# Shared FFN of a recurrent layer: down product with split weights stationary, split activations moving by 512, result transposed back once per batch

### Which function is being tuned?

```python
xn = _layernorm(x, axis=-1)
s = _L0_attn_ref(xn, norm_w, w_q, w_k, w_v, w_out, scorer_w, scorer_b)
# in _L0_ffn_ref, besides 8 routed experts:
shared = jax.nn.silu(x @ sg) * (x @ su) @ sd        # sg, su: 128 x 1024, sd: 1024 x 128
return shared + SCALE * routed.reshape(b, s, h)
# outside:
g = _silu(ffn)
x = x + s * g
```

### What does the change do?

The down weights are split once into high and low fp32r parts (ScalarE and GpSimd; the space is that of the attention's `wq2`). The activations of each slice are split too: ScalarE writes the high part, VectorE subtracts for the low part. Each slice's down product is then three matmuls with the weights stationary and 512 tokens moving, so that the result has features on the partitions; once per batch ScalarE copies it to SBUF, TensorE transposes it in four blocks and ScalarE saves it. The down product of a slice runs two slices behind gate and up (one before). Normalising the rows and scaling the turned rows move from VectorE to ScalarE, and the low part of the turned rows from VectorE to GpSimd (but for the first batch).

```diff
+            shift = [sb(f"shift{i}", [P, W]) for i in range(2)]
+            dT = late[:, 0, 0:S]
+            wsd2 = wq2
+            def act_parts(j):
+                return (wk2, wv2)[j % 4 // 2][:, :, (j % 2) * S:(j % 2 + 1) * S]
...
 # GpSimd
+                def turned_low(c):
+                    pool.wait_ge(xnT_high, c + 1)
+                    pool.tensor_tensor(xnT2[c % 2][:, 1, :], xnT[:], xnT2[c % 2][:, 0, :], ALU.subtract)\
+                        .then_inc(xnT_low, 1)
...
+                pool.wait_ge(wsd_high, 1)
+                pool.tensor_tensor(wsd2[:, 1, :], wsd[:].rearrange("p j d -> p (j d)"), wsd2[:, 0, :], ALU.subtract)\
+                    .then_inc(wsd_low, 1)
...
                     scatter(c, (0, 1))
+                    if c < B - 1:
+                        turned_low(c + 1)
...
 # VectorE
+                    dve.scalar_tensor_tensor(shift[i][:], mv[i][:, :, 0], -1.0, rstd[i][:], ALU.mult, ALU.mult)\
+                        .then_inc(shift_ready, 1)
...
-                def ln_d(c, i):
-                    for w in range(W):
-                        t = dve.tensor_scalar(xn_all[:, c, w, :], xn_all[:, c, w, :], mv[i][:, w, 0:1],
-                                              rstd[i][:, w:w + 1], ALU.subtract, ALU.mult)
-                    t.then_inc(xn_ready, 1)
...
-                def save_scaled(c):
-                    dve.wait_ge(th_done, c + 1)
-                    dve.tensor_scalar(hT_all[:, c, :], tx[1][:], normw[:, 0:1], None, ALU.mult).then_inc(hT_saved, 1)
...
 # VectorE, silu_up(b, j)
-                    wait(dve, dn_done, n - 1)
+                    wait(dve, act_low, n - 1)
                     dve.tensor_tensor(acts[:, j % 2, :], sil[:, j % 2, :], up[j % 2][:], ALU.mult)\
                         .then_inc(act_ready, 1)
+                    if not (isinstance(n, int) and n == 0):
+                        act_low_part(n - 1, (j - 1) % SB)
+
+                def act_low_part(n, j):
+                    dve.wait_ge(act_high, n + 1)
+                    dve.tensor_tensor(act_parts(j)[:, 1, :], acts[:, j % 2, :], act_parts(j)[:, 0, :], ALU.subtract)\
+                        .then_inc(act_low, 1)
...
 # ScalarE
+                def normed_rows(c, i):
+                    act.wait_ge(shift_ready, c + 1)
+                    for w in range(W):
+                        t = act.activation(xn_all[:, c, w, :], xn_all[:, c, w, :], ACT.Identity,
+                                           bias=shift[i][:, w:w + 1], scale=rstd[i][:, w:w + 1])
+                    t.then_inc(xn_ready, 1)
+
+                def save_scaled(c):
+                    act.wait_ge(th_done, c + 1)
+                    act.activation(hT_all[:, c, :], tx[1][:], ACT.Copy, scale=normw[:, 0:1]).then_inc(hT_saved, 1)
+
+                def act_high_part(n, j):
+                    act.wait_ge(act_ready, n + 1)
+                    wait(act, dn_done, n - 3)
+                    act.activation(act_parts(j)[:, 0, :], acts[:, j % 2, :], ACT.Copy).then_inc(act_high, 1)
+
+                def save_down(b):
+                    act.wait_ge(dn_done, b * SB + SB)
+                    wait(act, sh_done, b * 1)
+                    act.activation(dT, down[:], ACT.Copy).then_inc(dT_saved, 1)
+
                 def save_shared(b):
-                    act.wait_ge(dn_done, b * SB + SB)
-                    act.activation(ffn_all[:, b, :, :].rearrange("p w d -> p (w d)"), down[:], ACT.Copy)\
+                    act.wait_ge(sh_done, b + 1)
+                    act.activation(ffn_all[:, b, :, :].rearrange("p w d -> p (w d)"), tx[1][:], ACT.Copy)\
                         .then_inc(ffn_saved, 1)
...
 # TensorE, down_part(b, j)
-                    pe.wait_ge(act_ready, b * SB + j + 1)
+                    pe.wait_ge(act_low, b * SB + j + 1)
...
+                    w2, a2 = [wsd2[:, k, j * D:(j + 1) * D] for k in range(2)], act_parts(j)
+                    pe.matmul(down[:], w2[0], a2[:, 0, :], start=(j == 0), stop=False, skip_group_check=True)
+                    pe.matmul(down[:], w2[1], a2[:, 0, :], start=False, stop=False, skip_group_check=True)
+                    pe.matmul(down[:], w2[0], a2[:, 1, :], start=False, stop=(j == SB - 1), skip_group_check=True)\
+                        .then_inc(dn_done, 1)
+
+                def turn_shared(b):
+                    pe.wait_ge(dT_saved, b + 1)
+                    pe.wait_ge(hT_saved, min(b + 2, B))
                     for w in range(W):
-                        t = pe.matmul(down[:, w * D:(w + 1) * D], acts[:, j % 2, w * P:(w + 1) * P], wsd[:, j, :],
-                                      start=(j == 0 and w == 0), stop=(j == SB - 1), skip_group_check=True)
-                    t.then_inc(dn_done, 1)
+                        t = pe.transpose(tx[1][:, w * D:(w + 1) * D], dT[:, w * P:(w + 1) * P], ident[:])
+                    t.then_inc(sh_done, 1)
...
 # TensorE, body
-                        if j >= 1:
-                            down_part(b, j - 1)
+                        if j >= 2:
+                            down_part(b, j - 2)
                         elif not first:
-                            down_part(b - 1, SB - 1)
+                            down_part(b - 1, SB - 2 + j)
+                        if j == 3 and not first:
+                            turn_shared(b - 1)
```

More of the change, by code:

```diff
@@ L219, in stage1 @@
             lnac, lnbc, lncc, rtc, pc = sem("lnac"), sem("lnbc"), sem("lncc"), sem("rtc"), sem("pc")
+            act_high, act_low = sem("act_high"), sem("act_low")
+            wsd_high, wsd_low = sem("wsd_high"), sem("wsd_low")
+            shift_ready, dT_saved, sh_done = sem("shift_ready"), sem("dT_saved"), sem("sh_done")
+            shift = [sb(f"shift{i}", [P, W]) for i in range(2)]
[3 more added lines that the diff above has]
+                return (wk2, wv2)[j % 4 // 2][:, :, (j % 2) * S:(j % 2 + 1) * S]
             block = s1.enter_context(nc.Block())
@@ L342, in _ @@
                 root_guess(2)
+                turned_low(1)
                 norm_guesses(2)
@@ L371, in ln_a @@
                         dve.wait_ge(x_loaded[c], (DMA, DMA, (B - 2) * DMA)[c])
+                    wait(dve, xn_ready, c - 1)
                     for w in range(W):
@@ L487, in body @@
                 def body(b, i, first=False, last=False):
+                    more = not (isinstance(b, int) and b >= B - 2)
                     silu_up(b, 0)
@@ L492, in body @@
                     else:
-                        if not last:
-                            ln_d(b + 1, 1 - i)
                         route_c(b)
-                    more = not (isinstance(b, int) and b >= B - 2)
                     silu_up(b, 1)
                     if first:
-                        ln_d(b + 1, 1 - i)
+                        ln_c(b + 1, 1 - i)
                         route_b(b)
@@ L506, in body @@
                     if first:
-                        ln_c(b + 1, 1 - i)
                         ln_a(b + 2, i)
@@ L511, in body @@
                         route_c(b)
-                    if not last:
-                        turned_low(b + 1, 1 - i)
                     silu_up(b, 4)
@@ L516, in body @@
                         route_d(b)
-                        save_scaled(b)
                     if more:
@@ L530, in body @@
                     silu_up(b, 7)
-                    if not last:
-                        save_scaled(b + 1)
                 assert SB == 8
@@ L537, in _ @@
                 ln_b(0, 0)
-                ln_d(0, 0)
                 ln_a(1, 1)
@@ L547, in _ @@
                 in_turn(dve, body)
+                act_low_part(B * SB - 1, SB - 1)
                 for i in range(2):
@@ L584, in body @@
                             high_parts(1)
-                        if j == 0 and not first:
-                            save_shared(b - 1)
+                        if not (first and j == 0):
+                            act_high_part(n - 1, (j - 1) % SB)
+                        if j == (1 if first else 0) and not last:
+                            normed_rows(b + 1, 1 - i)
+                        if j == 1 and not first:
+                            save_down(b - 1)
                         if j == 2 and not last:
                             turned(b + 1, 1 - i)
+                        if j == 4:
+                            if first:
+                                save_scaled(b)
+                            else:
+                                save_shared(b - 1)
+                        if j == 7 and not last:
+                            save_scaled(b + 1)
                 for f in range(2):
@@ L593, in _ @@
                     act.dma_start(wsu[:, cols], su[:, cols]).then_inc(wu_loaded[f], DMA)
+                normed_rows(0, 0)
                 high_parts(0)
+                act.wait_ge(small_loaded, 4 * DMA)
                 turned(0, 0)
+                act.wait_ge(wsd_loaded[0], DMA)
```

(20 more changed lines are left out.)

### What did one profiled run look like?

How to read it: one execution, slowest core, us unless ns; L and a number is a source line. 1 busy time by engine, 2 the same in 40 slices (tenths; PEclk the granted TensorE clock), 3 DMA queues, 4 the chain that set the end, 5 groups by cost and what they waited for, 6 DMA issues and landing times.

```text
span 784.3 us, 19343 instructions
## 1 busy us (share of the span) xinstructions
PE 739.3 (94%) x6062; PEld 637.5 (81%) x6062; DVE 523.6 (67%) x2109; ACT 442.0 (56%) x1467; POOL 430.4 (55%) x539
## 2 busy tenths in 40 slices
PE   3999999997999998999999999999999999999996
PEld 2888888987999986888877877877877877878875
DVE  5977777654444634767587587587587587587674
ACT  3233332324343423888587587587587587587583
POOL 4485555545233500676476476476476476476472
PEclk9999999999999999999999999999999999999999
DMA  9910000012233301000001000001001001000001
GB/s 266 274 42 26 28 24 24 31 31 91 75 102 119 104 18 31 12 18 2 11 19 29 10 17 28 10 17 28 10 17 28 10 17 28 10 17 28 11 19 41
DMA packets 43786, 33.88 MB, mean 43 GB/s; under 512 B 3904, under 2 KB 38720, under 8 KB 43712
## 3 DMA queue, kind: packets, MB, share of 16 engines
q1 hardware_dynamic: 39040, 23.60, 10.4%
q0 software_dynamic: 4096, 8.40, 3.8%
q10 hardware_dynamic: 576, 1.05, 0.5%
HBM read 20.98 MB, written 12.06 MB: 42 GB/s over the span
## 4 chain that ended last, share of the span: by engine, by line
PE 42%; DVE 7%; ACT 6%; issue 5%; POOL 0%; DVEq 0%; POOLq 0%; ACTq 0%
PE bank L1165 8%; PE bank L1226 7%; PE bank L1215 6%; PE bank L1183 5%; PE bank L150 5%; ACT ex L1458 4%; PE bank L151 4%; PE bank L152 4%; PE bank L1193 2%; DVE sm L1316 2%; ACT pT L1476 2%; DVE qT L1334 1%; DVE kT L1336 1%; DVE vv L1339 1%; DVE late L1352 1%
## 5 line engine op out<-in xcount | busy, mean ns | idle before, releaser
L1458 ACT ACTIVATE ex<-sm,nmx 128x160 f32<-128x160 f32 x512 | 211.3, 419 | 12.5 <-DVE nmx L1316 12.4
L1540 POOL TENSOR_TENSOR prob<-ex,rec 128x512 f32<-128x512 f32 x128 | 133.4, 1042 | 149.8 <-DVE rec L1325 147.7
L1316 DVE CUSTOM_DVE_ANT_0 sm<-bank,maskb 128x160 f32<-128x160 f32 x512 | 132.5, 319 | 22.8 <-issue 12.4
L1476 ACT ACTIVATE pT<-bank 128x512 f32<-128x512 f32 x128 | 69.6, 589 | 104.2 <-PE bank L1215 104.2
L582 ACT ACTIVATE sil<-bank 128x512 f32<-128x512 f32 x64 | 38.3, 598 | 108.4 <-PE bank L152 108.2
L1458 ACT ACTIVATION_READ_ACCUMULATOR ex<-sm,nmx 128x1 f32 x512 | 98.0, 191 | 0.0
L1165 PE MATMUL bank<-kT,qT 64*128 64x160 f32 x1024 | 88.7, 310 | 1.3 <-DVE nmx L1316 1.3
L1165 PEld LDWEIGHTS bank<-kT,qT 64*128 64x128 f32 x1024 | 72.8, 186 | 11.5 <-issue 5.3
L316 POOL DMA_INDIRECT xg_dram<-xn_all,dest_all x64 | 65.2, 1018 | 29.9 <-issue 16.8
L620 PEld LDWEIGHTS bank<-wsd,acts 128*128 128x128 f32 x512 | 66.5, 191 | 10.2 <-DVE acts L477 5.4
L1549 POOL DMA_INDIRECT g_st<-eo_dram,gd x64 | 62.6, 978 | 21.0 <-issue 13.3
(11 more groups left out here) (217 smaller groups left out, 1719.9 us busy)
## 6 DMA issues: line engine op xcount, KB each, us to landing
xg_dram<-zeros SPq DMA_DIRECT2D x1, 2560.0 KB, 11.8
xgr<-xg_dram SPq DMA_DIRECT2D x8, 320.0 KB, 3.6
eo_dram<-late SPq DMA_DIRECT2D x8, 320.0 KB, 2.8
xn_all<-in_L_attn_x SPq DMA_DIRECT2D x8, 256.0 KB, 5.3
wge<-in_L_ffn_rg SPq DMA_DIRECT2D x8, 256.0 KB, 3.7
wue<-in_L_ffn_ru SPq DMA_DIRECT2D x8, 256.0 KB, 3.8
wde<-in_L_ffn_rd SPq DMA_DIRECT2D x8, 256.0 KB, 2.9
x_fin<-in_L_attn_x SPq DMA_DIRECT2D x8, 256.0 KB, 2.8
```

The source lines that it names most:

```text
L1316: t = dve.tensor_tensor_reduce(out=sm[w % 2][:, c0 + c, :], in0=o[:, c * KEYS:(c + 1) * KEYS], in1=maskb[:, w, :], scale=-1.0, scalar=BIG, ...
L1458: t = act.activation(ex[w % 2][:, c, :], sm[w % 2][:, c, :], ACT.Exp, bias=nmx[w % 2][:, c:c + 1], scale=-1.0, accum_out=ssum[w % 2][:, c: ...
L1476: act.activation(dst, o[:], ACT.Copy).then_inc(turn_evac, 1)
L1540: t = pool.tensor_tensor(dst[:, w, :, :], ex[w % 2][:, :, k0:k1], rec[w % 2][:].unsqueeze(2).to_broadcast([P, HG, k1 - k0]), ALU.mult)
```

### How long did it take before?

| what | value |
|---|---|
| time, median of 3 runs | 786.55 us (785.05 to 788.47) |
| the profiled execution: own time, span | 786.39 us, 784.3 us |
| PE busy over the span | 739.3 us (94%) |
| PE weight loads | 637.5 us (81%) |
| DVE, ACT, POOL busy | 523.6, 442.0, 430.4 us |
| down matmuls of the shared FFN (L620), first and last start | 21.2 and 183.5 us |
| ACT save of the shared result (L574), mean of one | 600 ns |

### Faster or slower?

Slower: a run takes 3.5% more time than it did.

The changed kernel takes 814.37 us (median of 5 runs, 812.36 to 815.73) against 786.9 us before (median of 5): 1.035 times as long (95% interval 1.032 to 1.037), 27.5 us slower. The forecast was 786.5 us with a range to 794.

A forecast was written before the change was run, and what follows sets the result against it. TensorE, closely followed by VectorE, was taken to bound the shared FFN. Gains of about 1 us (six middle batches) and 1.5 (last) against losses of 1.5 (first), 0.5 (start) and 1.5 (end) sum near zero: 786.5 us, between 779 and 794.

The forecast's parts named there:

- TensorE's saving: Shared FFN: slices about 0.21 us shorter, less about 0.45 us for transposes; net 1.2 us a batch, 10 us in all.
- The lumps: Shared FFN: VectorE's routing work in slices 0, 1 and 4, 5 delays low parts; TensorE loses 1.6 and about 1.0 us.
- the two losses: TensorE's waits of 1.6 and about 1.0 us for late low parts, bringing a batch from 18.8 to near 21.4 us.
- the batch without waits at the down product: Shared FFN: eight slices of nine 0.23 us steps, 16.4 us, plus about 2.4 for turns and logits: 18.8 us.
- A gain of 1 us over six batches: Shared FFN: each of six middle batches said to gain, in all about 1 us.
- pure relief: Shared FFN: loads moved to ScalarE and GpSimd said to relieve VectorE; no size given.
- The strongest way to a slower kernel: Lumps and longer hand-overs (multiply, rounding, subtraction) stall TensorE another 1.2 us in each of seven batches: about 795 us.
- The end: End of the shared FFN: copy, turn and second copy behind one another lose 1.5 us.
- The last batch: Shared FFN's last batch, free of routing for a next batch, gains 1.5 us.
- The first: Shared FFN's first batch, already crowded on VectorE, loses about 1.5 us.

### Why was the prediction wrong?

The main cause first. The down product with split activations needs a subtraction of 128x512 on VectorE for each of 64 slices, and TensorE waits for it. Left out, with ScalarE's rounding and TensorE's matmuls kept, it lets stage 1 end at 177.9 us; with it stage 1 ends at 204.5 us. These 26.6 us stand against 8.2 us that the rest of the change saves (186.1 to 177.9 us). Part of the 26.6 needs a partner: 9.6 us go away when a subtraction of equal size, which the change had moved to GpSimd, runs on VectorE again instead of beside it (204.5 to 194.9 us). A second cause has nothing to do with the FFN: the attention loop became 8.3 us slower because VectorE's instructions ahead of it grew by 15. The kernel before the change, with only 15 waiting instructions put in there, went from 786.48 to 794.66 us.

Point by point:

- TensorE's saving. Said: 1.2 us a batch, 10 us in all. Measured with the subtraction left out: a batch of 19.6 us instead of 21.0, 1.4 us, and 8.2 us over stage 1 with its longer end. The size held, in part by luck. The 21.0 us have a stop in them that the forecast had not seen: in each middle batch before the change TensorE waits near 0.6 us at the down product for VectorE's multiply, as the row below shows, and the kernel without the subtraction has no such wait.

```profile
111.53 1.16 PE L620 MATMUL bank<-wsd,acts 128*128 128x128 f32 x8 [0.62 <-DVE acts L477]
```

- The lumps. Said: routing work in slices 0, 1 and in slices 4, 5 delays the low part by 1.6 and 1.0 us beyond TensorE's slack of two slices, 2.6 us a batch. Measured where nothing else disturbed VectorE (low part of the turned rows back on it): waits of 1.29 and 1.38 us, 2.7 us. The mechanism and the sum were right, the split into 1.6 and 1.0 was not, and one more slice of slack took 1.6 us of a batch away.
- The step that failed: the comparison of a batch after and before, "with the two losses it takes near 21.4 us against 21.6". Both numbers were wrong. The 21.6 was the length of a window that had been chosen, not a period read from the trace; the period is 21.0 us. And the batch without waits at the down product is 19.6 us, not 18.8: beside the 16.4 us of split products, the 2.4 estimated for turns and logits came out as 3.2, some short stops for other things among them. With these two numbers in place the same argument gives 19.6 + 2.7 = 22.3 us, 1.3 us slower a batch, and that is what was measured with the low part on VectorE (22.4, 22.2 and 22.1 us for three batches). A gain of 1 us over six batches becomes a loss of near 8.
- The missing term: the work moved to GpSimd was taken as pure relief. GpSimd's subtraction of 128x512 (1.29 us) meets VectorE's, which then takes 2.30 us instead of 0.68 in four middle batches, and up to 1.8 us in three other places: what the subtractions take above 0.68 us adds up to 8.8 us. With GpSimd's subtraction put back on VectorE, stage 1 is 9.6 us shorter and the kernel 10.4 us faster (800.86 to 790.50 us, both with the attention loop at the same place), although VectorE then has more to do. The trace of before had the sign: beside GpSimd's scaling of the rows (105.64 to 106.68 us) VectorE's addition of 8 elements, `carry`, took 0.92 us, where it takes 0.17 us after the change:

```profile
105.78 0.92 DVE L453 TENSOR_TENSOR carry<-carry,tsum 128x8 f32<-128x8 f32 x1
...
105.64 1.04 POOL L304 TENSOR_TENSOR h_st<-xn_all,r_all 128x512 f32<-128x512 f32 x1 [2.56 <-DVE xn_all L406]
```

- On the same term: the Trainium skill, "SBUF — State Buffer", section "Who interferes with whom", says that a VectorE instruction with two SBUF inputs contends with a GpSimd instruction that reads SBUF, as its second input comes through a read interface that the two share, and it calls what they share an exclusive lock. The trace agrees: 104.25 + 1.29 us is 105.54, and VectorE's subtraction ends 0.56 us behind that. It does not show the order, since VectorE's record begins 0.45 us ahead of GpSimd's. The subtraction and `carry` have two SBUF inputs; the multiply reads one input from PSUM and kept its 0.69 us. Two SBUF tensors are not needed in every case: before the change an addition of a constant to one tensor of 128x4, `var` (46.37 us), took 1.29 us beside GpSimd's scaling, where it takes 0.17 us elsewhere.
- The other missing term: nothing was said of the attention stage, as its code is the same. At each of five returns to its start its loop on VectorE has one stop before (12.4 us in five), two after (18.8 us in ten), and none when moved 32 instructions further. From first to last score that is 451.9, 460.2 and 446.0 us. The Trainium skill, "Runtime: NRT & Kernel Launch", section "Instruction fetch mechanics", tells of instructions fetched in blocks of 256, of which most engines hold two, and of a stop when a taken branch goes to a block that is not held. The three measured places fit: the loop has 284 instructions, counted in the trace from one branch back to the next, and lies over two or over three such blocks, depending on where it starts. Where the blocks begin no run shows, nor why the second stop comes only behind the second masked score, so this reading is likely and not shown; that the place alone decides is shown.
- The strongest way to a slower kernel: named as 1.2 us more of stalls a batch, 795 us. The direction was right. It had the lumps and the hand-overs in it, but neither of the two causes, GpSimd's subtraction and the loop's place, that carried 18 us of the loss.
- The end. Said 1.5 us. From the last gate product to the experts' first transposes it was 5.9 us before and 8.5 us after: 2.6 us. The first gate product was not later but 0.9 us earlier. The last batch, said to gain 1.5 us, gained 1.0 (16.0 to 15.0 us from its positions to its last gate product). The first, said to lose 1.5, lost 2.6 (25.2 to 27.8 us from its first gate product to the second positions).

The sum, over the 28.0 us between the marks of the two profiled executions: 9.6 us of stage 1 by GpSimd's subtraction; 8.8 us by the waits for the other low parts, net of TensorE's saving, with start and end; 8.3 us by the loop's place; 1.3 us in the expert stage, which were gone too when the loop was moved 32 instructions on (123.5 us from the end of stage 1 to the first score, against 125.2), in a way that is not shown.

One comparison must be read with care. With three slices of slack and the low part on VectorE the kernel is 0.7% faster than the one before, but its stage 1 ends at 185.9 us, where it ended at 186.1. Its gain is the attention loop's better place (446.6 us from first to last score instead of 451.9).

### What carries over to other kernels?

When work moves from one engine to save another, add up the engine that receives it slice by slice, against a period that has been read from the trace between two equal instructions, not from a window. Before work goes to GpSimd, look at which VectorE instructions that read their inputs from SBUF will run beside it, and whether TensorE waits for them; here 0.6 us of VectorE work was cheaper than 1.3 us of GpSimd work. And when a kernel has a loop that is repeated late, compare the stages behind the change first: a shift of 15 instructions was worth 8 us here, and a kernel that seems 0.7% faster may owe it to nothing else.

### What did the runs show of the hardware that was not expected?

- VectorE's attention loop costs 451.9, 460.1 (and 460.2) or 446.0 us from first to last score, by its place in the instruction stream alone: as it was, 15, or 47 instructions later (15 by the change and 32 put in).
- An instruction that only waits for a semaphore long since reached takes 0.098 us on VectorE: 80 of them took 8 us, and the waits show them as idle time.
- ScalarE's normalising of a batch's rows takes 1.64 us for four instructions of 128x128, VectorE's took 1.12 us; rounding 128x512 to fp32r takes 0.62 us on ScalarE.
- A subtraction of 128x512 takes 1.29 us on GpSimd and 0.68 us on VectorE, and 2.30 us on VectorE when GpSimd's runs beside it. Small ones are held up too: 1.96 us instead of 0.16 for a product of 128x4, 1.56 instead of 0.23 for an addition of 128x4.
